# Constant-weight matmuls ahead of three waits of TensorE in the local attention

## The edit

A helper `fill` multiplies constant weights (wqk_hi, 128x128, by 512 columns of it) into a given PSUM bank, a given number of times, and nothing reads the result: the real matmuls behind it start the bank anew. For each "top" the bank's wait now stands first, then the fills, then the wait for q_apart. For each "place" the wait for bank TR stands first, then the fills, then the wait for the spread. The counts are 6, 3 and 10 fills ahead of the first top of turns 0, 2 and 3; 1 ahead of each other top of turns 0 and 1 (15 in all); and 3, 5, 5 and 7 ahead of "place" of turns 0, 3, 6 and 7. That is 54 matmuls of 512 columns on each core. No other engine's program changes.

```diff
+        FILL_TOP = {(0, 0): 6, (2, 0): 3, (3, 0): 10, **{(n, u): 1 for n in range(2) for u in range(QBANKS) if n or u}}
+        FILL_PLACE = {0: 3, 3: 5, 6: 5, 7: 7}
+
+        def fill(pe, bank, count):
+
+            for _ in range(count):
+                pe.matmul(ps[:, bank, :], wqk_hi[:, 0, 0, :], wqk_hi[:, 1, :, :].rearrange("p g n -> p (g n)"),
+                          start=True, stop=True)
+
         def wa_pe(pe, step):
...
                 k = TOP_AT[step]
-                if u == 0:
-                    pe.wait_ge(q_apart_in[n % 2], GH * 16 * (n // 2 + 1))
                 if k >= 3:
                     pe.wait_ge(top_taken, 2 * (k - 2))
                 else:
                     pe.wait_ge(cat_ready, 2)
+                fill(pe, k % 3, FILL_TOP.get((n, u), 0))
+                if u == 0:
+                    pe.wait_ge(q_apart_in[n % 2], GH * 16 * (n // 2 + 1))
                 for s in range(2):
...
                 _, n = step
+                bank_free(pe, step)
+                fill(pe, TR, FILL_PLACE.get(n, 0))
                 pe.wait_ge(negtop_spread, n + 1)
-                bank_free(pe, step)
                 for k in range(2):
```

## What the kernel has to compute

```python
qkv = x @ Wqkv.T + bqkv                      # 16 heads of 8 features
scores = einsum('bhnd,bhnod->bhno', q, K_all) * scale   # K_all: keys at offsets 0..64, 96, 128, 192 behind the query
scores = where(valid, scores + pos_bias, -inf)
out = einsum('bhno,bhnod->bhnd', softmax(scores), V_all)
y = (flat * sigmoid(x @ Wgate.T + bgate)) @ Wout.T + bout
```

## The kernel as it stood

| | before |
|---|---|
| time, median of 3 | 345.79 us (344.30 to 346.24) |
| profiled execution, its own time | 346.33 us |
| span of the profiled core (core 1) | 344.5 us |
| spans of the 8 cores | 332.8 to 344.5 us |
| mean granted clock of the 8 cores | 0.925 (core 1) to 0.949 |
| TensorE matmul busy on core 1 | 293.6 us (85%) |
| VectorE / ScalarE / GpSimd busy | 206.9 (60%) / 157.5 (46%) / 81.5 (24%) us |

### Its profile

The page is one execution under the profiler, slowest core; times in us unless marked ns, Lnnn a source line. Parts: engine busy times, 40 slices in busy tenths (PEclk is TensorE's granted clock), DMA queues, the critical chain, the costliest instruction groups (busy, mean ns, idle before and its releaser), DMA issues.

```text
span 344.5 us, 5252 instructions; the slowest of 8 cores (332.8 to 344.5 us)
## 1 busy us (share of the span) xinstructions
PE 293.6 (85%) x1892; PEld 233.2 (68%) x1892; DVE 206.9 (60%) x705; ACT 157.5 (46%) x250; POOL 81.5 (24%) x78
## 2 busy tenths in 40 slices
PE   0999979989769999987985799989878888989991
PEld 0499857679747777674874577878656656857781
DVE  2720200387978858848579467687675645585854
ACT  1455134530037677650324248623443557747860
POOL 2288300051140201341021602402233510020101
PEclk9999996999869999997579789999988899999997
DMA  6779810000000000014202213531990000000011
GB/s 156 193 233 270 200 28 0 3 0 2 2 0 0 1 2 0 0 20 86 40 9 37 58 24 58 112 79 30 224 198 0 2 2 0 2 1 0 3 30 30
DMA packets 41042, 18.39 MB, mean 53 GB/s; under 512 B 28868, under 2 KB 37944, under 8 KB 41016
## 3 DMA queue, kind: packets, MB, share of 16 engines
q1 hardware_dynamic: 36520, 10.90, 14.8%
q0 software_dynamic: 4208, 6.51, 7.4%
q10 hardware_dynamic: 288, 0.65, 0.8%
HBM read 12.88 MB, written 0.58 MB: 39 GB/s over the span
## 4 chain that ended last, share of the span: by engine, by line
PE 42%; DVE 24%; issue 9%; POOL 7%; DMA 6%; ACT 6%; SPq 5%; POOLq 0%; ACTq 0%; DVEq 0%
PE ps L1133 4%; DVE ps L1241 4%; DVE stats L261 3%; PE ps L91 3%; PE ps L701 3%; POOL spread L1028 3%; PE ps L702 3%; PE ps L92 3%; PE ps L93 3%; DMA wk_raw<-in_L_WK 3%; PE ps L1082 3%; PE ps L1107 2%; PE ps L1114 2%; POOL rstd L280 2%; SPq L1323 2%
## 5 line engine op out<-in xcount | busy, mean ns | idle before, releaser
L280 POOL TENSOR_TENSOR rstd<-rstd,minus_half 128x4 f32<-128x4 f32 x18 | 19.0, 1054 | 149.8 <-DVE rstd L267 149.8
L701 PE MATMUL ps<-hid_hi,h 128*128 128x512 f32 x128 | 51.4, 402 | 0.5 <-DVE hid_lo L788 0.3
L702 PE MATMUL ps<-hid_lo,h 128*128 128x512 f32 x128 | 50.4, 394 | 0.0
L1241 DVE CUSTOM_DVE_ANT_0 ps<-ps,bias_q 128x224 f32<-128x224 f32 (+6 forms) x128 | 43.9, 396 | 10.2 <-PE ps L1082 9.8
L1191 ACT ACTIVATE prob<-ps 128x512 f32<-128x512 f32 (+2 forms) x46 | 24.7, 541 | 32.9 <-PE ps L1114 32.5
L1082 PE MATMUL ps<-kcat,q_apart 128*128 128x224 f32 (+6 forms) x128 | 27.6, 311 | 7.2 <-DMA q_apart<-qcat 5.3
L1114 PEld LDWEIGHTS ps<-qcat,k_apart 128*128 128x128 f32 x152 | 26.3, 203 | 7.0 <-issue 2.2
L1082 PEld LDWEIGHTS ps<-kcat,q_apart 128*128 128x128 f32 x128 | 22.3, 214 | 11.8 <-DMA q_apart<-qcat 6.7
L763 ACT ACTIVATE hid_hi<-ps,ff_scale 128x512 fp32r<-128x512 f32 x32 | 22.3, 698 | 16.7 <-PE ps L702 16.5
L701 PEld LDWEIGHTS ps<-hid_hi,h 128*128 128x128 f32 x128 | 24.2, 189 | 7.5 <-DVE hid_lo L788 1.1
L1114 PE MATMUL ps<-qcat,k_apart 128*128 128x256 f32 (+3 forms) x152 | 28.1, 291 | 0.9 <-DVE qcat L1261 0.6
(11 more groups left out here) (164 smaller groups left out, 653.4 us busy)
## 6 DMA issues: line engine op xcount, KB each, us to landing
h<-in_L_h1t POOLq DMA_DIRECT2D x2, 1024.0 KB, 13.0
h<-in_L_h2t POOLq DMA_DIRECT2D x2, 1024.0 KB, 13.5
q_apart<-qcat SPq DMA_DIRECT2D x32, 64.0 KB, 2.2
k_apart<-kcat SPq DMA_DIRECT2D x16, 88.0 KB, 3.5
bias_k_lo_raw<-bias_by_distance SPq DMA_DIRECT2D x2, 512.0 KB, 16.4
k_apart<-kcat SPq DMA_DIRECT2D x16, 64.0 KB, 2.0
x<-in_x SPq DMA_DIRECT2D x2, 256.0 KB, 6.6
wk_raw<-in_L_WK ACTq DMA_DIRECT2D x1, 512.0 KB, 8.9
```

Of the source, the lines that this page charges most:

```text
L280: nc.gpsimd.tensor_tensor(rstd[:, cols], rstd[:, cols], minus_half[:, :], ALU.pow).then_inc(rstd_ready, 1)
L701: pe.matmul(ps[:, bank, :], w[:, k, o * P:(o + 1) * P], hid_hi[i][src][:, k, :], start=(k == 0), stop=False)
L702: return pe.matmul(ps[:, bank, :], w[:, k, o * P:(o + 1) * P], hid_lo[i][src][:, k, :], start=False, stop=(k == NB - 1))
L1241: nc.vector.tensor_tensor_reduce(out=o, in0=o, in1=backwards(bias_q[:, g, 0:cols]), scale=1.0, scalar=-FAR, op0=ALU.add, op1=ALU.max, accu ...
```

## Timing with the edit

Run time went down by 1.1%.

| | before | after |
|---|---|---|
| median of 20 executions | 345.46 us | 343.39 us |
| ratio after / before | | 0.9888, interval 0.9844 to 0.9933 |
| spans of the 8 cores, profiled executions | 332.8 to 344.5 us | 332.2 to 344.0 us |
| mean granted clock of the cores | 0.925 to 0.949 | 0.949 to 0.974 |

A forecast was written before the change was run, and what follows sets the result against it. TensorE, busy throughout behind its waits at a low clock, was taken as the limit: 6.3 us back less 1.8 us of fills, about 4.5 net, less half a microsecond for VectorE, 4.0 us, so 341.8 us (337.0 to 346.8).

The forecast's parts named there:

- The half microsecond that it took off for VectorE: Where TensorE is busy throughout: VectorE, close behind, takes about half a microsecond of the net 4.5 us, leaving 4.0 us.
- the waits let the clock fall, and fills hold it: Waits before spreads (6.4 us) and query copies (5.3 us): low clock follows; fills keep TensorE busy, holding 2.4 GHz.
- the four slow stretches: 166 to 170, 170 to 174, 198 to 202, 256 to 260 us: full clock gives back 6.3 us.
- the long groups of fills: Fills placed in waits: cost little, since ten of them are 2.3 us and lie in the 3.1 us wait.
- the fills of turn 1: Eight single fills in turn 1, where TensorE is the limit: cost 8 x 0.23 = 1.8 us.

## Review

### Why the prediction was right, and where its terms were off

**The main cause.** The change is faster because TensorE's granted clock no longer falls to its lower level (1.2 GHz) in the first 28 us of the local attention. Counted from the first multiplication of queries by keys, the fourth turn (turn 3) starts at 28.3 to 28.4 us on every core, against 30.4 to 33.2 us before. With the fills of that stretch alone the kernel took 0.9949 of the time before (0.9913 to 0.9985) and kept 28.4 us; with the later fills alone it took 1.0012 (0.9972 to 1.0053). The same 54 fills with 32 columns each instead of 512 took 1.0129 (1.0075 to 1.0182): in a window of 10 us TensorE was busy for 10.00, the clock stood at 0.50, and nothing was gained. The new order of the waits without a fill took 0.9960 (0.9911 to 1.0009); that interval overlaps the one of the change, 0.9844 to 0.9933, but the stage from the first multiplication of queries by keys to the last of probabilities by values took 126.8 us on the median core, against 123.6 with the change.

The Trainium skill says in "TensorE: Matmul & The Clock Gate", section "What's actually happening", that the gated clock is the default and activity releases it. The traces agree in the direction: with the fills the clock is 1.00 at 166 to 174 us of core 1, without them 0.50 and 0.59. The busy time of the profile doesn't tell the clock, as the window with 10.00 of 10 us busy at 0.50 shows.

**Net size.** The forecast was 341.8 us from 345.79, a ratio of 0.988; the measured ratio is 0.9888 (0.9844 to 0.9933), and the median over all executions fell by 0.6% (345.46 to 343.39 us). The sum was made for core 1 of the profile, and there it nearly fits: the stage went from 128.4 to 124.6 us, 3.8 us, against 4.0 forecast. That it fits so well is partly luck. The sum took its gain from four stretches with about 12.6 us at the lower clock, where the stage of core 1 had about 31 in all; it left out 160 to 166 us, for one, at a clock of 0.50. By the start of turn 3 core 1 had gained 4.9 us (33.2 to 28.3), and 1.4 of it were gone by turn 4. The half microsecond that it took off for VectorE is shown by no run.

**That the waits let the clock fall, and fills hold it.** Right for the first 28 us, as the main cause above shows.

**What the four slow stretches give back, 6.3 us.** They did not all become fast, and what did was not all gain. At 166 to 174 us of core 1 the clock went to 1.00 as forecast, worth 3.6 us by the rows before. Around 198 to 202 us the slow time only moved: before, core 1's clock was low for 6.8 us between 34 and 44 us behind the first multiplication of queries by keys, and after, for 6.8 us too, between 33 and 40. There it meets "place" 2, TensorE's step for the maxima of turn 2, and the work behind it; no fill stands in the wait ahead of them. Ten more fills in that wait kept the clock up on 7 of 8 cores, and turn 4 then started at 46.1 us instead of 48.0 on the median core: so 1.9 us of the gain had been given back there. Around 256 to 260 us most of the slow time is gone: core 1 had two falls behind 95 us of the stage before and has one after, and the other cores had one or two and have none. Core 0, the same 15 us of the stage, before and after:

```profile
250.00:265.00 15.00, 12.56 (x123) 9.20 (x113) 9.35 (x30) 6.50 (x13) 6.48 (x8) 0.89 0.02 6
```

```profile
248.00:263.00 15.00, 12.56 (x146) 9.34 (x144) 9.89 (x30) 6.38 (x12) 6.07 (x7) 1.00 0.15 50
```

Yet from turn 4 to the last weigh core 0 takes 75.5 us after and 75.7 before, for the reason that follows.

**That the long groups of fills cost little, as they lie inside waits.** Wrong for two of them. A group starts only when its bank is free, and that can be late in the wait. On core 1 after the change the seven fills ahead of the last place (L1044) start at 254.81 us, behind VectorE's read of the bank:

```profile
254.08 0.69 DVE z L1302
254.81 1.86 PE ps L1044 x7
256.67 0.46 PE ps L1102 x2
```

They lie on the chain that sets the end, and the place (L1102) comes after them; so do the five fills of place 3. Over the 8 cores, the median place 7 starts 0.98 us behind the end of GpSimd's spread against 0.05 before, and place 3 starts 0.79 us behind it against 0.05. That is 1.7 us on the path (0.93 + 0.74). Without the fills of these places, and without the ten ahead of turn 3, both delays are 0.14 us. The late fall that the fills removed is worth about as much: with the ten more fills told above, the stretch from turn 4 to the last weigh took 76.9 to 77.2 us on the cores with such a fall and 75.6 on the one that kept the clock throughout. The fills of places 0 and 6 ended inside their waits: the delays are 0.05 us.

**What the fills of turn 1 cost, 1.8 us.** Not settled. The fills of the first turn bring turn 1 from 4.3 to 4.6 us behind the first top on the typical core. Those of turn 1 weren't taken out alone, and turn 2 starts earlier with them (16.5 against 17.1 us).

**What the prediction didn't see: the cores differ.** It read one core, the slowest, and forecast a shorter stage. On five of the 8 profiled cores before, the stage took 122.7 to 123.2 us, less than the 123.5 to 124.6 after: there the clock was up again before place 2, and these cores lost little although they had about 24 us at the lower clock, against 7 after. What is gone is the long stages. With the waits reordered and no fill, all 8 cores took 124.4 to 127.6 us, so the short stage isn't the rule. Over many executions the median core spans 335.4 us against 337.6, and that is the gain: the slowest core did not come closer to the others (5.2 us above the median core after, 4.5 before), as the cores also differ ahead of this stage. The Trainium skill, "TensorE: Matmul & The Clock Gate", section "What's actually happening", says that the moment of the switch depends on where in a free-running period the work lands; that cores with the same program and inputs of the same shape differ by 5.7 us in this stage before (128.4 - 122.7) fits it, though no run moved that moment by itself, so this is not shown.

### What to carry to other kernels

Where the granted clock is 0.50 behind a wait, constant multiplications in the wait can pay, but count them against the moment when their bank comes free and not against the length of the wait, and look for the next wait that stays empty, as the clock can fall there instead. A clock that stays up isn't yet time won: five cores had about 24 us at the lower level and a shorter stage than any core after, with 7 to 10 us. Test a fill by the granted clock and not by TensorE's busy time. With 8 cores and the slowest as the metric, lay all cores of the trace over each other before costing a change: the slowest core can show a stage that is 5 us longer than that of most others (here 128.4 against 123.0 us), and a change can lengthen the short stages a little (to 123.6 us) and still win by removing the long ones.

### What was not expected of the hardware

Fills of 32 columns, with a full weight load each, didn't hold the clock: it stood at 0.50 for the whole of a 10 us window with weight loads busy for 9.42 us and matmuls for 10.00, and the kernel lost 1.3%. A fall of the clock can move from a wait into the work behind it. Against the five cores with the short stage before, turn 3 started 2.3 us earlier after the change (28.3 against 30.6 us behind the first top) and turn 4 later (48.0 against 47.2 to 47.5 us). On these cores the clock was low from about 29 to 35 us, in the wait ahead of place 2 at 37 us; after, it was low from 33 to 40 us, and place 2 came at 35.6. From place 2 to turn 4 it took 12.2 to 12.6 us then, and 10.2 to 10.7 before.
